# A Mamba tower on one core: norm roots made three steps ahead, softplus finished on GpSimd, the last third of u*dt turned in the next step

**Trace summary.** One profiled execution on the slowest core, in us unless ns is written; L12 is line 12 of the kernel. 1 busy time (PEld: TensorE's weight loads), 2 busy tenths in 40 slices (PEclk: granted clock), 3 DMA queues, 4 the chain that ended last, 5 costly groups with the idle time before them and its releaser, 6 DMA issues.

```text
span 12466.4 us, 203948 instructions
## 1 busy us (share of the span) xinstructions
PE 11136.9 (89%) x64280; PEld 6780.3 (54%) x64368; DVE 10316.1 (83%) x8503; ACT 9708.9 (78%) x20518; POOL 9757.0 (78%) x4959
## 2 busy tenths in 40 slices
PE   4999999999999999999999999999999999978777
PEld 2555555555555555555555555555555555542222
DVE  6888888888888888888888888888888888877777
ACT  5878878878878878878788878788888878856666
POOL 5888888888888888888888888888888888861110
PEclk8999999999999999999999999999999999988898
DMA  2111111111111111111111111111111111110000
GB/s 63 50 50 56 53 48 58 49 50 58 47 54 55 48 53 58 45 56 55 46 57 55 47 54 58 44 58 56 48 53 58 46 52 59 44 39 16 16 15 16
DMA packets 591687, 605.92 MB, mean 49 GB/s; under 512 B 47729, under 2 KB 580898, under 8 KB 590242
## 3 DMA queue, kind: packets, MB, share of 16 engines
q1 hardware_dynamic: 587554, 585.62, 14.6%
q0 software_dynamic: 3072, 6.30, 0.3%
HBM read 568.73 MB, written 10.49 MB: 46 GB/s over the span
## 4 chain that ended last, share of the span: by engine, by line
POOL 39%; PE 22%; issue 22%; DVE 13%; ACT 1%; POOLq 1%; DVEq 0%; DMA 0%; ACTq 0%; SPq 0%
POOL state L605 31%; DVE state L1142 6%; PE b_bank L1472 5%; PE y_bank L1485 4%; POOL exp_t L630 3%; POOL xn_rs L596 2%; PE b_bank L1669 2%; POOL dt_w L619 2%; PE y_bank L1650 2%; PE c_bank L1517 2%; DVE u_buf L1105 2%; POOL gated L612 1%; PE k_bank L1425 1%; PE f_bank L1417 1%; DVE u_buf L1113 1%
## 5 line engine op out<-in xcount | busy, mean ns | idle before, releaser
L605 POOL TENSOR_TENSOR state<-state,c_bc 128x1024 f32<-128x1024 f32 x3072 | 7640.6, 2491 | 1396.3 <-DVE state L1142 1378.9
L1142 DVE TENSOR_TENSOR_SCAN state<-decay,b_bank 128x1024 f32<-128x1024 f32 x3072 | 6991.3, 2279 | 1694.8 <-PE b_bank L1472 1643.9
L848 ACT ACTIVATE decay<-dt_w,ea 128x508 f32<-128x508 f32 x6144 | 4025.5, 708 | 228.8 <-DVE state L1142 194.6
L1472 PE MATMUL b_bank<-d_b,dtu_t 64*128 64x256 f32 x24576 | 3552.6, 408 | 388.2 <-DVE state L1142 159.7
L1485 PEld LDWEIGHTS y_bank<-ident,state 128*128 128x128 f32 x24576 | 2836.1, 143 | 1255.8 <-issue 1118.1
L1485 PE MATMUL y_bank<-ident,state 128*128 128x128 f32 x24576 | 3311.1, 278 | 8.9 <-POOL state L605 7.9
L1472 PEld LDWEIGHTS b_bank<-d_b,dtu_t 64*128 64x128 f32 x24576 | 2158.7, 189 | 1088.9 <-issue 668.9
L861 ACT ACTIVATE d_b<-id,bt 128x64 f32<-128x64 f32 x8192 | 2055.1, 335 | 0.0
L1417 PE MATMUL f_bank<-xn_rs,win 96*128 96x512 f32 x1536 | 895.4, 712 | 143.7 <-POOL xn_rs L596 138.7
L1351 DVE TENSOR_TENSOR d_b<-d_b,b_bank 128x512 f32<-128x512 f32 x1024 | 666.4, 685 | 223.6 <-PE b_bank L1669 194.5
L789 ACT ACTIVATE exp_t<-u_buf 128x512 f32<-128x512 f32 x384 | 239.4, 623 | 637.4 <-DVE u_buf L1105 637.4
(11 more groups left out here) (223 smaller groups left out, 11352.8 us busy)
## 6 DMA issues: line engine op xcount, KB each, us to landing
c_bc<-c_scratch SPq DMA_DIRECT2D x1024, 512.0 KB, 3.7
win<-in_w_in_dram SPq DMA_DIRECT2D x16, 576.8 KB, 4.3
c_scratch<-bct SPq DMA_DIRECT2D x512, 8.0 KB, 1.5
wbk<-in_w_back_dram SPq DMA_DIRECT2D x16, 288.0 KB, 4.0
xn_rs<-dt_w SPq DMA_DIRECT2D x32, 128.0 KB, 2.3
xn_rs<-state SPq DMA_DIRECT2D x32, 128.0 KB, 2.3
xn_rs<-win SPq DMA_DIRECT2D x32, 128.0 KB, 2.3
h_scratch<-c_bc SPq DMA_DIRECT2D x4, 768.0 KB, 3.5
```

Source lines behind the costliest of these rows:

```text
L605: pool.tensor_tensor(s_j, s_j, c_bc[:, QN * q:QN * q + QN, 2 * S * pr:2 * S * (pr + 1)].rearrange("p n (b t) -> p b n t", b=2), ALU.mult). ...
L848: act.activation(decay[:, grp % 3, :, n, 1:S], nd[:, :, 1:S], ACT.Exp, scale=ea[:, a:a + 1]).then_inc(decay_full, 1)
L1142: dve.tensor_tensor_scan(state[:, j % RS, :, :, :].rearrange("p a n t -> p (a n t)"), decay[:, j // 2 % 3, 2 * pr:2 * pr + 2, :, :].rearra ...
L1472: ins = pe.matmul(out_v, dtu_t[rows, i, 2 * pr + h, :], d_b[rows, pr, h, QN * q:QN * q + QN, :], start=True, stop=True)
```

**Old kernel.**

- measured time, median of 3: 12479.04 us
- the profiled execution's own time: 12468.17 us
- its span: 12466.4 us
- TensorE matmul busy: 11136.9 us (89%)
- VectorE busy: 10316.1 us (83%)
- ScalarE busy: 9708.9 us (78%)
- GpSimd busy: 9757.0 us (78%)
- chain that ended last, by engine: POOL 39%; PE 22%; issue 22%; DVE 13%

**Task.**

```python
def rmsnorm(x, w):
    return x * lax.rsqrt(jnp.mean(x * x, axis=-1, keepdims=True) + EPS) * w

def mamba_layer(x, p):                     # H=192, I=384, N=16, R=48, K=4; 16 layers
    h = rmsnorm(x, nw)
    u, z = jnp.split(jnp.einsum('blh,ch->blc', h, in_w), 2, axis=-1)
    u = jax.nn.silu(causal_conv(u, cw, cb))
    dt_r, Bm, Cm = split(jnp.einsum('bli,ci->blc', u, xp_w))
    dt = jax.nn.softplus(jnp.einsum('blr,ir->bli', dt_r, dtw) + dtb)
    # per token: h = exp(dt*A)*h + (dt*u)*B ;  y = h @ C
    y = selective_scan(u, dt, -jnp.exp(a_log), Bm, Cm, Dp) * jax.nn.silu(z)
    return x + jnp.einsum('bli,hi->blh', y, ow)
```

**Modification.**

- The squares, their sum and the inverse root of the norm are made for step g+3 instead of g+2, in two rows that alternate; their sum uses `c_bank` and stands in TensorE's slot 13 instead of 15. x is weighed in ScalarE's slot 14 instead of 18, and scaled in GpSimd's slot 15 instead of 22. ScalarE waits for the norm's sum of g+3 in slot 14, ahead of the third `abs_relu`.
- The end of softplus: VectorE adds the relu part in one operation on all three blocks in slot 16 (`less_relu`), and GpSimd takes the logarithm off it in slots 16, 17 and 22. Before, GpSimd did a subtraction in slots 16 to 18 and VectorE one in slots 18 to 20.
- u*dt on GpSimd: blocks 0 and 1 in slots 18 and 19 (19 and 20 before), block 2 in slot 0 of the next step (21 before). TensorE turns them in slots 20, 22 and 1 of the next step (21, 22, 23 before); ScalarE keeps block 2 in slot 2 instead of 0.
- The two halves of out_proj use two banks; waits and banks are changed to match. The last four steps are written out. The load of the next layer's w_in is issued ahead of the C rows' stores.

```diff
-        rs = xn_rs[:, KT, :]
+        rs = (xn_rs[:, KT, :], xn_rs[:, KT + 1, :])
-        NORM_BANK = k_bank
-        TURN_BANKS = (k_bank, f_bank, k_bank)
+        NORM_BANK = c_bank
+        TURN_BANKS = (k_bank, f_bank, c_bank)
-        OUT_BANK = c_bank
+        OUT_BANKS = (k_bank, c_bank)
 # GpSimd
-            def add_ln(fi, m):
-
+            def take_ndt(fi, m):
                 if m == 0:
                     pool.wait_ge(ln1_ready, fi.count(1, 1))
-                pool.tensor_tensor(w_t[:, m, :], w_t[:, m, :], exp_t[:, m, :], ALU.subtract).then_inc(q_ready, 1)
+                    pool.wait_ge(pre_ready, fi.count(1, 1))
+                need(pool, decay_full, fi.count(2 * SLOTS, 2 * PER_IB * (m + 1) - 2 * SLOTS))
+                pool.tensor_tensor(ndt[:, m, :], exp_t[:, m, :], w_t[:, m, :], ALU.subtract).then_inc(ndt_ready, 1)
...
-                    if front and j in (16, 17, 18):
-                        add_ln(f, j - 16)
-                    if front and j in (19, 20, 21):
-                        take_dtu(f, j - 19)
-                    if norm and j == 22:
+                    if j == 0 and not first:
+                        take_dtu(g, 2)
+                    if norm and j == 15:
                         scale_x(h)
+                    if front and j in (16, 17, 22):
+                        take_ndt(f, (16, 17, 22).index(j))
+                    if front and j in (18, 19):
+                        take_dtu(f, j - 18)
 # ScalarE
-                    if norm and j == 9:
-                        square(h)
+                    if far and j == 9:
+                        square(g.plus(3))
...
                         if j in (12, 13, 14):
+                            if norm and j == 14:
+                                act.wait_ge(ww_in, h.layers(16))
+                                if far:
+                                    act.wait_ge(norm_full, h.count(1, 2))
                             abs_relu(f, j - 12)
...
+                    if norm and j == 14:
+                        weigh_x(h)
-                    if norm and j == 16:
-                        ln_square(h)
+                    if far and j == 16:
+                        ln_square(g.plus(3))
 # VectorE
-            def take_ndt(fi, m):
-                dve.wait_ge(q_ready, fi.count(IB, m + 1))
-                dve.wait_ge(rel_ready, fi.count(IB, m + 1))
-                need(dve, decay_full, fi.count(2 * SLOTS, 2 * PER_IB * (m + 1) - 2 * SLOTS))
-                dve.scalar_tensor_tensor(out=ndt[:, m, :], in0=rel_t[:, m, :], scalar=-1.0, in1=w_t[:, m, :],
-                                         op0=ALU.mult, op1=ALU.subtract).then_inc(ndt_ready, 1)
+            def less_relu(fi):
+
+                dve.wait_ge(less_ready, fi.count(1, 1))
+                dve.wait_ge(rel_ready, fi.count(IB, IB))
+                dve.scalar_tensor_tensor(out=exp_t[:, :, :], in0=rel_t[:, :, :], scalar=-1.0, in1=exp_t[:, :, :],
+                                         op0=ALU.mult, op1=ALU.add).then_inc(pre_ready, 1)
...
-                        if j in (18, 19, 20):
-                            take_ndt(f, j - 18)
+                        if j == 16:
+                            less_relu(f)
 # TensorE
+                    if j == 1 and not first:
+                        turn_dtu(g, 2)
...
+                    if far and j == 13:
+                        norm_sum(g.plus(3))
                     if j == 14 and not first:
                         out_proj(b, 0, front)
-                    if norm and j == 15:
-                        norm_sum(h)
...
-                    if front and j >= 21:
-                        turn_dtu(f, j - 21, norm)
+                    if front and j in (20, 22):
+                        turn_dtu(f, (j - 20) // 2)
```

More of the change, by code:

```diff
@@ L217, in lm_tower @@
         ln1_ready = sem("ln1_ready")
-        q_ready = sem("q_ready")
+        pre_ready = sem("pre_ready")
         ndt_ready = sem("ndt_ready")
@@ L317, in steps_loop @@
             step(Step(0, 1))
[L318 to L323, removed]
+            with eng.Fori(1, steps // 2 - 2) as it:
+                step(Step(it, 0))
+                step(Step(it, 1))
+            step(Step(0, steps - 4))
+            step(Step(0, steps - 3), far=False)
+            step(Step(0, steps - 2), far=False, norm=False)
+            step(Step(0, steps - 1), far=False, norm=False, front=False)
         GR = 4
@@ L474, in spread_c @@
             def spread_c(f, first=False, next_layer=None, back_layer=None):
+                if next_layer is not None:
+                    sp.wait_ge(z_ready, f.count(IB, IB))
+                    load_in(next_layer)
                 sp.wait_ge(hi_ready, f.count(2, 1))
@@ L481, in spread_c @@
                                  ).then_inc(c_out, 16)
-                if next_layer is not None:
-                    sp.wait_ge(z_ready, f.count(IB, IB))
-                    load_in(next_layer)
                 sp.wait_ge(c_out, f.count(64, 64))
@@ L595, in scale_x @@
                 pool.wait_ge(xr_ready, fi.count(1, 1))
-                pool.tensor_tensor(xn, xn, rs.unsqueeze(1).to_broadcast([KP, KT, CH]), ALU.mult
+                pool.tensor_tensor(xn, xn, rs[fi.parity].unsqueeze(1).to_broadcast([KP, KT, CH]), ALU.mult
                                    ).then_inc(xn_ready, 1)
@@ L632, in take_dtu, with step @@
                 ins.then_inc(dtu_ready, 1)
-            def step(g, first=False, front=True, norm=True):
+            def step(g, first=False, front=True, norm=True, far=True):
                 f, h, b = g.plus(1), g.plus(2), g.plus(-1)
@@ L639, in step @@
                         gate_z(b, j // 2 - 1)
-                    if front and j in (16, 17, 18):
-                        add_ln(f, j - 16)
-                    if front and j in (19, 20, 21):
-                        take_dtu(f, j - 19)
-                    if norm and j == 22:
+                    if j == 0 and not first:
+                        take_dtu(g, 2)
+                    if norm and j == 15:
                         scale_x(h)
+                    if front and j in (16, 17, 22):
+                        take_ndt(f, (16, 17, 22).index(j))
+                    if front and j in (18, 19):
+                        take_dtu(f, j - 18)
             scale_x(Step(0, 0))
             for m in range(IB):
-                add_ln(Step(0, 0), m)
+                take_ndt(Step(0, 0), m)
             for m in range(IB):
@@ L754, in square @@
             def square(fi):
-                need(act, x_ready, fi.count(KT, -3 * KT))
-                need(act, f_full, fi.count(FUSES, 2 * IB - FUSES))
+                need(act, x_ready, fi.count(KT, -4 * KT))
+                need(act, f_full, fi.count(FUSES, 2 * IB - 2 * FUSES))
                 act.activation(xn, x_all[:, :, fi.tokens()], ACT.Square).then_inc(sq_ready, 1)
@@ L762, in ln_square @@
                 act.wait_ge(norm_full, fi.count(1, 1))
-                need(act, xn_ready, fi.count(1, 0))
-                act.activation(rs, NORM_BANK[0:KP, :], ACT.Ln, bias=epst[0:KP, 0:1], scale=1.0 / H
+                need(act, xn_ready, fi.count(1, -1))
+                act.activation(rs[fi.parity], NORM_BANK[0:KP, :], ACT.Ln, bias=epst[0:KP, 0:1], scale=1.0 / H
                                ).then_inc(ln_ready, 1)
@@ L768, in inverse_rms @@
                 act.wait_ge(ln_ready, fi.count(1, 1))
-                act.wait_ge(ww_in, fi.layers(16))
-                act.activation(rs, rs, ACT.Exp, scale=-0.5).then_inc(rs_ready, 1)
+                act.activation(rs[fi.parity], rs[fi.parity], ACT.Exp, scale=-0.5).then_inc(rs_ready, 1)
             def weigh_x(fi):
@@ L889, in step @@
                         decays(f, j + 4 - SLOTS)
-                    if j == 0:
+                    if j == 2:
                         keep_dtu(g, 2)
@@ L911, in step @@
                             soft_exp(f)
-                    if norm and j == 16:
-                        ln_square(h)
+                    if norm and j == 14:
+                        weigh_x(h)
+                    if far and j == 16:
+                        ln_square(g.plus(3))
                     if front and j == 16:
                         soft_ln(f)
[L916 to L919, removed]
+                    if far and j == 16:
+                        inverse_rms(g.plus(3))
                     if front and 19 <= j < 23:
                         spread_diag(f, j - 19)
-                    if front and j in (22, 23):
-                        keep_dtu(f, j - 22)
+                    if front and j in (21, 23):
+                        keep_dtu(f, (j - 21) // 2)
             p = Step(0, 0)
@@ L928, in _ @@
             ln_square(p)
+            act.wait_ge(ww_in, p.layers(16))
             inverse_rms(p)
@@ L935, in _ @@
                 tanh_z(p, m)
+            act.wait_ge(f_full, 2 * IB)
             square(p.plus(1))
+            ln_square(p.plus(1))
+            inverse_rms(p.plus(1))
+            square(p.plus(2))
```

(59 more changed lines are left out.)

**Outcome.** Slower: a run takes 3.8% more time than it did.

The changed kernel takes 12951.28 us (12935.88 to 12960.77) against 12477.94 us before (medians of four runs each); the ratio is 1.0379, with a 95% interval of 1.0363 to 1.0396. Spread over the 126 steps of the prediction's sum, the 473 us are 3.76 us a step. The trace from 5000 to 7000 us shows the same: 542 scans in it make a step of 2000 x 24 / 542 = 88.6 us, where it was 84.8 us.

A forecast was written before the change was run, and what follows sets the result against it. TensorE, busy 85.83 of 92 us, was taken to set the pace. Net 3.0 - 1.0 - 0.4 = 1.6 us a step, times 126 steps, 200 us faster: 12280 us, range 12130 to 12450.

The forecast's parts named there:

- VectorE changes three short operations for one of about 1.7 us, no loss: In softplus, VectorE's three short operations become one of about 1.7 us, which was claimed to cost nothing.
- The change moves the scaling to slot 15, where GpSimd had 0.4 to 1.1 us gaps: Scaling x in GpSimd's slot 15, with one u*dt pair moved to the next step, takes 3.8 us off the step's end.
- About 3 us won: Gain per step from TensorE's waits for GpSimd (u*dt and scaled x), which were 3.5 us a step.
- The costs that were counted: Given back per step: 1.0 us for TensorE's wait at the last third's transposes, 0.4 us for GpSimd at slot 16.
- The late transposes: The last third's transposes stand one slot behind their product instead of two; TensorE waits about 1 us there.
- ScalarE's wait for the norm's sum: ScalarE waits for the norm's 1.96 us of matmuls ahead of the logarithm; some of that reaches GpSimd.
- ScalarE's logarithm: The logarithm comes later on ScalarE, and the delay reaching GpSimd at slot 16 was put at 0.4 us.
- The way to a slower kernel that was named: Later logarithm stalls GpSimd at slot 16 for 2.3 us, late transposes stall TensorE 2.7 us a step: 12670 us; slower, 0.17.

**Why the prediction was wrong.**

The forecast was 12280 us (12130 to 12450), 200 us faster. The kernel became 473 us slower, at 12951 us.

**The main cause.** VectorE's relu subtraction, which reads both inputs from SBUF and should take 1.73 us, took 5.36 us in every step. It starts while GpSimd scales x and ends 1.62 us after GpSimd has ended the scaling and the product behind it. For that time there is no scan, TensorE stands for 5.07 us, the granted clock falls to 1.2 GHz (0.50 to 0.56 of the full clock), and the next six matmuls of out_proj take 4.97 us instead of 2.82 us. With the operation left out the kernel took 12473 us, all of the loss, though its 1.73 us of work were gone too; cut to 24 of 1536 columns it still lasted 3.78 us, so most of its time is a wait; with the scaling of x put back to slot 22 and all of the work done it lasted 1.73 us and the kernel took 12596 us, 356 us less than the changed one.

The stall is the main cause, but the 356 us are not its price alone. With the scaling in slot 16, behind the product and the first subtraction of the logarithm, the relu subtraction took 1.73 us as well, and the kernel 12816 us, only 135 us less than the changed one: there TensorE waited 81.6 us in 2000 us for u*dt, 2.8 us with the scaling in slot 22. These two kernels differ in the place of the scaling alone, and by 220 us, so a scaling ahead of u*dt also costs time by what it delays on GpSimd.

**"VectorE changes three short operations for one of about 1.7 us, no loss": this step failed.** It took the length of the operation from its work, and put its wait for GpSimd at nothing; measured were 5.36 us. The trace before had the sign already: in it the first of the three subtractions (L1132) took 1.61 us and the two others 0.66 us, and the product beside `less` (L1125), VectorE's other operation on three blocks, took 3.77 us where it otherwise takes 2.36 us:

```profile
6056.21 1.73 DVE L1125 SCALAR_TENSOR_TENSOR exp_t<-dt_w,exp_t 128x1536 f32<-128x1536 f32 x1
6056.38 3.77 POOL L605 TENSOR_TENSOR state<-state,c_bc 128x1024 f32<-128x1024 f32 x1 [0.40 <-DVE state L1142]
...
6061.23 2.37 POOL L605 TENSOR_TENSOR state<-state,c_bc 128x1024 f32<-128x1024 f32 x1 [1.08 <-DVE state L1142]
...
6067.20 1.28 POOL L619 TENSOR_TENSOR dt_w<-dt_w,exp_t 128x512 f32<-128x512 f32 x1
6067.42 1.61 DVE L1132 SCALAR_TENSOR_TENSOR dt_w<-rel_t,dt_w 128x512 f32<-128x512 f32 x1
...
6071.15 0.66 DVE L1132 SCALAR_TENSOR_TENSOR dt_w<-rel_t,dt_w 128x512 f32<-128x512 f32 x1
```

The Trainium skill, page "SBUF — State Buffer", section "SBUF: two separate sides", calls the port pair that VectorE and GpSimd share an exclusive lock, which a VectorE operation with two SBUF inputs needs against a GpSimd operation that reads SBUF, held for a whole instruction. The trace agrees in the lengths: a product held up by `less` takes 3.79 us, 1.43 us more than its 2.36 us, and the scans, with one input in PSUM, stay at 2.28 us beside any of them. In the trace of the changed kernel an operation that is already waiting is also passed over at a handover: VectorE's missed the one between scaling and product.

**"The change moves the scaling to slot 15, where GpSimd had 0.4 to 1.1 us gaps": this step failed with it.** The gap ahead of the product of slot 16 was 1.08 us, and the scaling takes 2.36 us, so the two now run back to back, just where VectorE comes with the relu subtraction. With the old softplus put back and the rest of the change kept, VectorE's three pieces took 3.24 us each instead of 0.99 us, and the kernel 12942 us. With the new softplus put alone into the kernel before, the scaling in its old slot, the kernel took 12391 us, 92 us faster than before. So the softplus part was good by itself, and with the scaling in slot 15 VectorE was held up in either form of it.

**"About 3 us won" a step from TensorE's waits for GpSimd: this step failed too.** TensorE's wait for the scaled x went from 24.5 us in 2000 us to none, the one for u*dt from 57.3 to 20.4 us, the latter while TensorE stood 136.9 us for the scan. With the relu subtraction left out, the kernel was only level with the one before (ratio 0.9995). In that run TensorE waits 61.5 us for u*dt, 42.4 us of them for the last third (3.5 us in every second step), 20.1 us for GpSimd's products, for which its matmuls did not wait before, and 45.8 us for ScalarE's diagonals of B (8.3 us before), up to 4.1 us at a time. All of its waits together are 145.3 us, against 151.1 us before: they had changed their place.

**The costs that were counted.** The late transposes were put at 1 us a step; without the stall they cost 42.4 / 23.7 = 1.8 us. ScalarE's wait for the norm's sum, expected for 1.96 us of matmuls, was 2.4 us a step. Moving it behind the exp changed nothing (12824 us against 12816 us, both with the scaling in slot 16). No trace has GpSimd waiting for ScalarE's logarithm, which was put at 0.4 us: GpSimd's 1.84 us wait in slot 16 was for VectorE's operation.

**The way to a slower kernel that was named** (the logarithm late for GpSimd, the transposes late for TensorE, 12670 us) was not the one that happened. Its direction had a chance of 0.17; that a slower kernel came out speaks for no part of that way: TensorE waited 0.9 us a step for the late third (20.4 / 22.6), not 2.7 us, and GpSimd never for the logarithm.

**What stays open.** The kernel with the scaling back in slot 22 and the new softplus is 205 us slower than the kernel before with the new softplus (12596 against 12391 us). That is the norm three steps ahead, the weighing in slot 14, the last third in the next step, the moved transposes and the changed banks together; no run took them apart. Whether ScalarE's wait for the norm's sum makes the diagonals of B late was not tested where TensorE waits for them. Nor do the runs settle who gets the turn at a handover: the relu subtraction was passed over behind the scaling, and with the operation moved to slot 15 it got the turn behind a product (3.81 us).

**What to carry to other kernels.**

Where VectorE and GpSimd both work from SBUF, cost a VectorE operation with two SBUF inputs by what GpSimd is doing at that moment. Here one operation took 1.73 us ahead of GpSimd's, 3.81 us behind one of them and 5.36 us behind two back to back. The idle gaps of GpSimd are then no free room: look first for operations whose length varies for one shape, such as 0.66 and 1.61 us, and compare a gap (1.08 us) with what is to go into it (2.36 us). And a stall of one engine should be priced with what it does to TensorE's clock, which here cost 2.15 us more on out_proj after a stand of 5.07 us.

**What the runs showed of the hardware that was not expected.**

- In VectorE an operation on 24 columns took 3.78 us behind two operations of GpSimd, and the same on 1536 columns 5.36 us: the wait does not shrink with the work, and the work comes on top.
- A waiting VectorE operation can be passed over. In the run with the old softplus beside the scaling in slot 15, one piece of 0.66 us took 4.98 us while GpSimd ended two halves of u*dt, a product and a third half.
- TensorE's granted clock was 0.50 and 0.56 in the 7 us after a stand of 5.07 us, and 1.00 in the 3 us ahead of it. The Trainium skill, page "TensorE: Matmul & The Clock Gate", section "Part 1: The HAM clock gate (the "warmup" mystery)", names the two levels 1.2 and 2.4 GHz; the trace agrees, with drive's matmuls at 2.08 us for eight instead of 1.14 us.
